# Half of the adjacency blocks of nine groups as high and low short-float parts

## What was changed

In groups 0 to 8 the last two blocks of each chunk are no longer multiplied in float32. ScalarE copies those two blocks of `adj` (128 x 1024) into a short-float (F32R) tile, the high part; GpSimd (chunks 0 to 35) or VectorE (chunks 36 to 107) subtracts it from the original into a second short-float tile, the low part. `gated` is split the same way, half a piece at a time. TensorE sums three products for such a block: high x high, high x low, low x high. There are three pairs of buffers for the parts, in the memory that `early` uses afterwards. The loads of `early` start four chunks later and are bundled, and three steps of TensorE's epilogue order stand one unit later.

```diff
+    SB = CB // 2
+    SPLITS = 3
+    SPLIT_GROUPS = NG - 3
+    QX = SPLIT_GROUPS * NC
...
+        def due_at(e, later):
+
+            return QS + (start_of(e) + later) // UC + 2
...
+            def gated_low(n):
+
+                pool.wait_ge(gated_hi_made, n + 1)
+                pool.tensor_tensor(gated_lo[:, n * SB:(n + 1) * SB, :], gated[:, (n + 1) * CB - SB:(n + 1) * CB, :],
+                                   gated_hi[:, n * SB:(n + 1) * SB, :].bitcast(F32), ALU.subtract).then_inc(gated_lo_made, 1)
+
+            def adj_low(q):
+
+                pool.wait_ge(adj_hi_made, q + 1)
+                pool.tensor_tensor(adj_lo[q % SPLITS], adj_late[q % RINGS], adj_hi[q % SPLITS].bitcast(F32), ALU.subtract).then_inc(adj_lo_pool, 1)
+
+            for q in range(QS):
+                adj_low(q)
+                if q % SUPER == 0:
+                    gated_low(q // SUPER)
...
+            def gated_high(n):
+
+                act.wait_ge(*piece_vec.at(n, "gated"))
+                act.activation(gated_hi[:, n * SB:(n + 1) * SB, :], gated[:, (n + 1) * CB - SB:(n + 1) * CB, :],
+                               ACT.Copy).then_inc(gated_hi_made, 1)
+
+            def adj_highs(a, b):
+
+                for q in range(a, min(b, QX)):
+                    act.wait_ge(chunk_full[q % RINGS], 16 * (q // RINGS + 1))
+                    if q >= SPLITS:
+                        act.wait_ge(chunk_summed, q - SPLITS + 1)
+                    act.activation(adj_hi[q % SPLITS], adj_late[q % RINGS], ACT.Copy).then_inc(adj_hi_made, 1)
...
             def epilogue(g):
+                adj_highs(due_at(g, 0), due_at(g, 2))
                 epi_exp(g)
                 if g == NG - 2:
                     masks(0, 0, 1)
                     masks(0, 1, 1)
+                adj_highs(due_at(g, 2), due_at(g, 8))
                 ln_seed(epi_act, epi_vec, g, "out", estat)
+                adj_highs(due_at(g, 8), due_at(g, 12))
                 seed_next(g)
+                adj_highs(due_at(g, 12), due_at(g, 16))
                 epi_turn(g)
-                epi_r(g)
                 if g + 1 < NG - 1:
                     copy_acc(g + 1)
+                adj_highs(due_at(g, 16), due_at(g, 18))
+                epi_r(g)
+                adj_highs(due_at(g, 18), due_at(g + 1, 0))
 
             for v in range(-LEAD, NP * PU):
-                for part, n in due(piece_parts, v):
-                    part(n)
+                n, k = v // PU, v % PU
+                if v >= 0 and k == 0:
+                    gated_high(n)
+                for part, m in due(piece_parts, v):
+                    part(m)
                 if v == 2 - LEAD:
                     gumbel()
+                if v == -1:
+                    adj_highs(0, 1)
+                if v >= 0 and k < SUPER:
+                    adj_highs(SUPER * n + k + 1, SUPER * n + k + 2)
+            adj_highs(QS + 1, due_at(0, 0))
...
                 for j in range(part * CB // parts, (part + 1) * CB // parts):
-                    mm = pe.matmul(acc0[g % 3], gated[:, c * CB + j, :], slot0[:, j, :],
-                                   start=c == 0 and j == 0, stop=c == NC - 1 and j == CB - 1)
+                    if g < SPLIT_GROUPS and j >= CB - SB:
+                        if j == CB - SB:
+                            pe.wait_ge(gated_lo_made, c + 1)
+                            if q < QS:
+                                pe.wait_ge(adj_lo_pool, q + 1)
+                            else:
+                                pe.wait_ge(adj_lo_vec, q - QS + 1)
+                        b = c * SB + j - (CB - SB)
+                        cols = slice((j - (CB - SB)) * PW, (j - (CB - SB) + 1) * PW)
+                        hi, lo = adj_hi[q % SPLITS][:, cols], adj_lo[q % SPLITS][:, cols]
+                        pe.matmul(acc0[g % 3], gated_hi[:, b, :], hi, start=False, stop=False)
+                        pe.matmul(acc0[g % 3], gated_hi[:, b, :], lo, start=False, stop=False)
+                        mm = pe.matmul(acc0[g % 3], gated_lo[:, b, :], hi, start=False, stop=c == NC - 1 and j == CB - 1)
+                    else:
+                        mm = pe.matmul(acc0[g % 3], gated[:, c * CB + j, :], slot0[:, j, :],
+                                       start=c == 0 and j == 0, stop=c == NC - 1 and j == CB - 1)
...
-                for later, part in ((0, lambda e: epi_mix(e, 0)), (1, lambda e: epi_mix(e, 1)), (15, epi_turn),
-                                    (17, epi_r), (18, epi_h)):
+                for later, part in ((0, lambda e: epi_mix(e, 0)), (1, lambda e: epi_mix(e, 1)), (16, epi_turn),
+                                    (18, epi_r), (19, epi_h)):
...
+            def adj_lows(a, b):
+
+                for q in range(max(a, QS), min(b, QX)):
+                    vec.wait_ge(adj_hi_made, q + 1)
+                    vec.tensor_tensor(adj_lo[q % SPLITS], adj_late[q % RINGS], adj_hi[q % SPLITS].bitcast(F32),
+                                      ALU.subtract).then_inc(adj_lo_vec, 1)
+
+            LOWS = {2: 2, 3: 3, 4: 3, 5: 4, 6: 4, 7: 5, 8: 6, 9: 7, 10: 7, 11: 8, 13: 9, 14: 10, 15: 11, 16: 12, 18: 13}
...
+            adj_lows(QS, due_at(0, 0))
             for g in range(NG - 1):
-                for parts in epi_parts(g).values():
+                at = 0
+                for k, parts in epi_parts(g).items():
+                    adj_lows(due_at(g, at), due_at(g, LOWS[k]))
+                    at = LOWS[k]
                     for part in parts:
                         part()
+                adj_lows(due_at(g, at), due_at(g, 19))
...
                 heads(g)
+                adj_lows(due_at(g, 19), due_at(g + 1, 0))
```

More of the change, by code:

```diff
@@ L180, in build @@
             scratch = sb0("scratch", [P, SCRATCH])
+            GS = NC * SB * D
+            HS = SB * PW
+            with ExitStack() as halves:
+                splits = halves.enter_context(nc.sbuf_tensor("splits", [P, 2 * GS + 2 * SPLITS * HS], F32R))
             early = sb0("early", [P, EARLY * N])
+            assert 2 * GS + 2 * SPLITS * HS <= EARLY * N
+            gated_hi = splits[:, 0:GS].rearrange("p (t d) -> p t d", d=D)
+            gated_lo = splits[:, GS:2 * GS].rearrange("p (t d) -> p t d", d=D)
+            adj_hi = [splits[:, 2 * GS + k * HS:2 * GS + (k + 1) * HS] for k in range(SPLITS)]
+            adj_lo = [splits[:, 2 * GS + (SPLITS + k) * HS:2 * GS + (SPLITS + k + 1) * HS] for k in range(SPLITS)]
+            adj_late = [ring_mem[:, (k + 1) * CHUNK - HS:(k + 1) * CHUNK] for k in range(RINGS)]
         x8 = [scratch[:, i * PX:(i + 1) * PX] for i in range(XB)]
@@ L270, in build @@
         chunk_summed = sem("chunk_summed")
+        gated_hi_made, gated_lo_made = sem("gated_hi_made"), sem("gated_lo_made")
+        adj_hi_made, adj_lo_pool, adj_lo_vec = sem("adj_hi_made"), sem("adj_lo_pool"), sem("adj_lo_vec")
         acc_copied = sem("acc_copied")
@@ L363, in _ @@
             load_chunk(3)
-            ahead = [(s, v, w) for c in range(2) for s in range(EARLY) for v, w in LOADS[c]]
+            ahead = [(s, *LOADS[c][k:k + n]) for c in range(2) for s in range(EARLY) for k, n in ((0, 1), (1, 3))]
             for q in range(RINGS, QN):
@@ L368, in _ @@
                 load_chunk(q)
-                if q >= QN - 3 * NC and q % 2 == 0 and ahead:
-                    s, v, w = ahead.pop(0)
-                    load_units(s, s, v, w)
+                if q >= QX + RINGS and q % 2 == 0 and ahead:
+                    s, *units = ahead.pop(0)
+                    for v, w in units:
+                        load_units(s, s, v, w)
             for s in range(EARLY, SLOTS1):
```

## What the kernel has to compute

```python
h = relu(layernorm(x))
x_norm = layernorm(h, g_in, b_in)
gate = straight_through(argmax(x_norm @ Wn + bn + gumbel(u)))      # one number a node
view2 = (adj * gate[:, None] * gate[None, :]) @ x_norm
fusion_gate = sigmoid(concat([x_norm, view2]) @ Wg + bg)
fused = fusion_gate * (x_norm @ W1 + b1) + (1 - fusion_gate) * (view2 @ W2 + b2)
x = x + layernorm(fused + h, g_out, b_out)
# layer 2: masked softmax attention over the same adj, on relu(layernorm(x)); x = x + att @ H
```

## The kernel as it stood

| what | value |
|---|---|
| median of 3 runs | 1589.36 us (1587.3 to 1594.91) |
| the profiled execution's own time | 1582.95 us |
| its span in the trace | 1581.1 us |
| TensorE (PE) busy | 1467.9 us, 93% |
| VectorE (DVE) busy | 1230.7 us, 78% |
| ScalarE (ACT) busy | 1024.3 us, 65% |
| GpSimd (POOL) busy | 24.2 us, 2% |
| layer 1 | from the start to about 620 us |
| ring loads of 1 MB, from issue to landing | 5.9 us (median of 144) |

### Its profile

One profiled execution on the slowest core, in us unless ns is written; L12 is line 12 of the kernel. 1 busy time (PEld: TensorE's weight loads), 2 busy tenths in 40 slices (PEclk: granted clock), 3 DMA queues, 4 the chain that ended last, 5 costly groups with the idle time before them and its releaser, 6 DMA issues.

```text
span 1581.1 us, 19906 instructions
## 1 busy us (share of the span) xinstructions
PE 1467.9 (93%) x6685; PEld 1049.8 (66%) x6685; DVE 1230.7 (78%) x1875; ACT 1024.3 (65%) x1009; POOL 24.2 (2%) x35
## 2 busy tenths in 40 slices
PE   5999999999999995799999999999999999999998
PEld 3555544444444442688888888888888887888887
DVE  5666454544544769999999999999999999999990
ACT  3333100000000222899999999999999999999994
POOL 0000000000000000000000000000000000000000
PEclk9999999999999997799999999999999999999999
DMA  7999888888899976244444444444444454444410
GB/s 251 303 305 299 304 307 314 304 312 309 309 349 387 343 266 226 80 164 167 166 166 166 167 166 166 167 168 167 172 170 173 170 173 169 173 170 170 168 35 11
DMA packets 113611, 338.07 MB, mean 214 GB/s; under 512 B 8864, under 2 KB 58016, under 8 KB 95136
## 3 DMA queue, kind: packets, MB, share of 16 engines
q1 hardware_dynamic: 81888, 312.36, 56.5%
q10 hardware_dynamic: 31680, 25.17, 4.8%
HBM read 321.77 MB, written 15.73 MB: 213 GB/s over the span
## 4 chain that ended last, share of the span: by engine, by line
PE 33%; ACT 27%; DVE 19%; issue 19%; DMA 2%; ACTq 1%; DVEq 0%; POOLq 0%; POOL 0%; SPq 0%
PE psum L716 19%; ACT mask L537 10%; ACT probT L600 8%; PE psum L827 7%; ACT psum L580 3%; DVE early L1196 3%; ACT early L590 3%; PE psum L818 2%; DVE early L1205 2%; DMA scratch<-in_x_dram 2%; ACT stage L590 1%; DVE moments L872 1%; DVE early L1184 1%; DVE scratch L1060 1%; ACT scratch L475 1%
## 5 line engine op out<-in xcount | busy, mean ns | idle before, releaser
L827 PE MATMUL psum<-probT,feats 128*128 128x256 f32 x2304 | 559.6, 386 | 56.2 <-ACT probT L600 56.2
L716 PE MATMUL psum<-ring_mem,gated 128*128 128x512 f32 x1152 | 509.0, 594 | 1.0 <-DVE gated L1007 1.0
L827 PEld LDWEIGHTS psum<-probT,feats 128*128 128x128 f32 x2304 | 414.7, 190 | 129.2 <-ACT probT L600 82.9
L716 PEld LDWEIGHTS psum<-ring_mem,gated 128*128 128x128 f32 x1152 | 216.8, 191 | 247.9 <-issue 244.6
L600 ACT ACTIVATE probT<-psum 128x1024 f32<-128x1024 f32 x288 | 302.4, 1050 | 16.3 <-PE psum L818 16.3
L1205 DVE CUSTOM_DVE_ANT_0 stage<-stage,mask 128x3072 f32<-128x3072 f32 x48 | 161.2, 3359 | 9.1 <-DVE stage L1196 9.1
L818 PE MATMUL psum<-ident,early 128*128 128x128 f32 x1152 | 151.1, 275 | 7.7 <-ACT early L590 7.7
L1205 DVE CUSTOM_DVE_ANT_0 early<-early,mask 128x3072 f32<-128x3072 f32 x44 | 147.8, 3359 | 8.2 <-DVE early L1196 8.2
L818 PEld LDWEIGHTS psum<-ident,early 128*128 128x128 f32 x1152 | 134.7, 141 | 25.7 <-issue 10.3
L818 PE MATMUL psum<-ident,stage 128*128 128x128 f32 x1152 | 149.5, 273 | 0.1
L818 PEld LDWEIGHTS psum<-ident,stage 128*128 128x128 f32 x1152 | 133.1, 140 | 17.8 <-issue 2.1
(11 more groups left out here) (115 smaller groups left out, 1114.0 us busy)
## 6 DMA issues: line engine op xcount, KB each, us to landing
ring_mem<-in_adj_cols_dram SPq DMA_DIRECT2D x144, 1024.0 KB, 5.9
early<-in_adj_dram SPq DMA_DIRECT2D x72, 768.0 KB, 5.6
stage<-in_adj_dram SPq DMA_DIRECT2D x72, 768.0 KB, 5.5
early<-in_adj_dram SPq DMA_DIRECT2D x72, 256.0 KB, 3.1
stage<-in_adj_dram SPq DMA_DIRECT2D x72, 256.0 KB, 3.1
scratch<-carry ACTq DMA_DIRECT2D x12, 768.0 KB, 7.9
carry<-scratch ACTq DMA_DIRECT2D x12, 512.0 KB, 9.5
scratch<-in_x_dram SPq DMA_DIRECT2D x12, 256.0 KB, 9.2
```

The lines of the kernel that those rows point to most:

```text
L716: mm = pe.matmul(acc0[g % 3], gated[:, c * CB + j, :], slot0[:, j, :], start=c == 0 and j == 0, stop=c == NC - 1 and j == CB - 1)
L827: mm = pe.matmul(acc1[qs], feats[:, blk, :], probT[v % 2][:, j * 2 * P:(j + 1) * 2 * P], start=blk == 0, stop=blk == NT - 1)
```

## Expected

It took layer 1's adjacency product to be bound by TensorE. From 1589 us it subtracted 4 us in the prologue and 11 us after it, giving 1574 us, between 1550 and 1604 us.

## Timing with the edit

Change in run time: +6.0%.

The kernel became slower: 1687.4 us (median of 4 runs, 1683.73 to 1688.21) against 1591.94 us (4 runs), a ratio of 1.0597 with a 95% interval of 1.0567 to 1.0626. The forecast was 1574 us, between 1550 and 1604.

The account below looks back on a forecast made before the run.

Parts of the forecast that it names:

- The price of the passes: Layer 1's adjacency product on TensorE: float32 block 0.88 us, split block 0.69 us; 216 x 0.19 = 41 us saved.
- I count 4 us there: Prologue of layer 1: of 14 us saved on TensorE, 4 us counted, as VectorE's chain may wait for GpSimd.
- a third busy or less: ScalarE in layer 1: 108 added copies of 1.05 us each, on an engine said to have room.
- The other side: Prologue: GpSimd holds up VectorE's short steps 2 us per chunk, costing 40 us; 1609 us; any slower kernel 0.20.
- 11 of the 27 us: After the prologue: 11 us of TensorE's 27 us saving counted, with VectorE at 3.0 us a chunk against TensorE's 3.1.
- The transfers: After the prologue: loads would have to run at 350 GB/s, a DMA share of 0.98.

Follow-up runs that it names:

- the fastest variant: The changed kernel with both of ScalarE's copies (features and adjacency) ahead in its order, and low parts subtracted on 32 columns only: 1572.11 us (one run).

## Afterwards

### Why the prediction was wrong

The main cause of the 95 us is the way in which the low parts come about in the prologue: ScalarE's copy, then GpSimd's subtraction of 2.37 us, then TensorE, in a chain that the old kernel didn't have. It cost 75 us (the first 36 chunks summed by 261.6 us instead of 187.0). With the copies put ahead in ScalarE's order they were summed by 211.9 us, with GpSimd's work cut to 32 columns instead by 202.6 us, with both by 185.7 us. The second cause is VectorE's share in the 72 chunks that follow: that stage took 299.7 instead of 276.5 us, and 261.6 us when VectorE subtracted only 32 columns.

- **The price of the passes: near, with the saving a little too high.** The prediction had 0.88 us for a float32 block and 3 x 0.23 us for a split one, 27 us saved on TensorE after the prologue and 14 in it. Where little held TensorE up (both copies ahead, low parts on 32 columns) its busy time was 253.0 instead of 276.5 us after the prologue, and 151.6 instead of 161.4 us in it: 23.5 and 10 us. Even there the prologue ended only 1.3 us earlier than before, since TensorE waits for the chain that makes its features.
- **The step that failed: "I count 4 us there" for the prologue.** It set GpSimd's work of about 110 us (96 us measured) against 170 us of time, and found room. (Its 0.8 us for 256 columns was below the 936 ns of the row it named; at 2.37 us for 1024 columns the work was smaller still, so the engine's sum isn't what failed.) But a low part's delay counts, not the engine's sum: TensorE needs it two float32 blocks, 1.8 us, after the chunk before it, and it stood behind whatever ScalarE had first in its order. TensorE waited 68.6 us for low parts while GpSimd waited 130.9 us for ScalarE. ScalarE's 108 copies were let pass in the same way, as 1.05 us each on an engine "a third busy or less": they took that time, but not when they were due, and putting them ahead alone gave 49.7 us. The place of the copies in ScalarE's order stood in the diff. For each new wait the question was what its producer has in front of it, and what that waits for.
- **The other side was named, but too small.** The way to a slower kernel was that GpSimd's long operations hold up VectorE's short steps, at 1609 us; any slower kernel had a chance of 0.20. This happens. In the changed kernel a four-column step of VectorE took 661 ns on the mean instead of 157; with the copies ahead another took 1069 ns instead of 170, and when GpSimd was as busy there with short fills that read nothing, 21.5 of 26.2 us came back. But this way left out the order, and the clock.
- **The clock wasn't in the sum.** With stalls of about 3 us, once a piece of four blocks, the granted clock was 0.91 over the prologue instead of 1.00. TensorE's busy time rose from 161.4 to 171.7 us, where its work alone would have made it 151.6: an estimate of 20 us from these times.
- **The second step that failed: "11 of the 27 us" after the prologue, in truth 23 us lost.** The sum held that 3.0 us of VectorE a chunk go under 3.1 us of TensorE. VectorE's part was sized well (1220 ns a subtraction, 1.25 forecast; 214.5 us busy, 2.98 a chunk). TensorE's was too small, as it left out the epilogue's matmuls: without stalls it was busy for 253.0 us, 3.51 a chunk. So VectorE had 15% to spare by the sum, and still didn't keep up: its subtractions waited 54 us for ScalarE's copies, with the epilogue behind them. TensorE was idle for 33 us, with its clock at 0.95. With the epilogue's transposes two units later in TensorE's order, all 24.5 us of waits there went, but those at the low parts grew from 6.4 to 39.6 us, and the kernel was 26 us slower, about half of it in this stage.
- **The transfers: no limit.** They were to run at a share of 0.98; in the changed kernel the share is 0.59 and 0.83, and 0.92 after the prologue of the fastest variant.

For VectorE's steps with two inputs, what the delay depends on agrees with the Trainium skill, page "SBUF — State Buffer", section "Who interferes with whom". It says that a VectorE instruction with two SBUF inputs contends with a GpSimd instruction that reads SBUF, "not with one that only writes it", and that whoever comes second waits for the whole instruction. The traces agree: such a step on four columns took 1201 ns on the mean beside GpSimd's subtractions, with ends that fall on GpSimd's to 0.02 us, and 163 ns beside fills.

For the clock, the Trainium skill, page "TensorE: Matmul & The Clock Gate", section "What's actually happening", has the same two levels, 1.2 GHz when idle and 2.4 GHz when busy. The trace agrees, with a granted clock of 0.54 for 3.6 us behind a gap of 3.2 us.

What stays open: how much of the later stage's loss is the order of ScalarE's and VectorE's steps and how much the length of the subtractions, and what a better order there would give. Open too is the time of the last three groups, which have no split blocks: 144.5 us before, 149.4 in the changed kernel and 156.0 with the copies ahead. There it is 11.5 of the 60 us by which that kernel's profiled execution was longer than the old one's, beside 25 in the prologue, 22 in the later stage and 2 in layer 2.

### What to carry to other kernels

A cheaper instruction on the bottleneck engine that needs a prepared operand brings a new chain, and the chain is priced by its delay: who makes the operand, what stands before that in its engine's order, and what that waits for. An engine with half of its time free isn't a free engine when its steps are ordered and short. A long GpSimd operation that reads SBUF can hold a VectorE step with two SBUF inputs until it ends, however short that step is: here steps of 0.16 us took 1.1 to 2.2 us. And taking one stall out of two in a chain may show little (9 us here, against 50 for both), so it is no proof that the stall was harmless.

### What was unexpected of the hardware

- The hold reaches further than two-input steps, and further than GpSimd's reads. With the copies ahead, a one-input `TENSOR_SCALAR` on four columns took 1069 ns on the mean instead of 170, and ended 0.02 to 0.03 us after GpSimd's subtraction. With GpSimd's subtractions replaced by fills that read nothing it took 311 ns (at most 571), and in all 19 cases in which it began during a fill it ended within 0.07 us after that fill. The two-input step beside it wasn't held by fills at all.
- A short-float pass of 512 columns takes 0.23 us start to start (122.21, 122.44, 122.67, 122.91 in the changed kernel) and 0.43 us at the lower clock (134.81, 135.24, 135.67), about as much as one of the two passes of a float32 block at the full one (0.44 us, 509.0 us / 1152).
- GpSimd's subtraction of 128 x 1024 took 2372 ns, VectorE's 1220 ns: 1.94 times.
